# Four chunks in two alternating lanes, 64x64 value blocks, and expert gates by DMA and GpSimd

### What does this kernel compute?

```python
x += tanh(g) * attn_a0(ln(x), ctx)   # 16 heads of 8, bias, mask, softmax
x += tanh(g) * moe_f0(ln(x))         # 8 experts of 256, each takes its top 16 tokens of a sequence
x += tanh(g) * attn_a1(ln(x), ctx)   # 16 heads of 64, causal softmax
x += tanh(g) * int8_f1(ln(x))        # rounded to int8 by row, one 128x128 matmul
x += tanh(g) * attn_a2(ln(x), ctx)   # 16 heads of 8, masked, relu(s)**2 / sum
x += tanh(g) * moe_f2(ln(x))         # below
x += tanh(g) * attn_a3(ln(x), ctx)   # 16 heads of 8, softmax
x += tanh(g) * fp4_f3(ln(x))         # gate, up, down of 512, inputs rounded to 4 bits

# moe_f2: every expert is computed for every token, then weighted by a gate that is mostly 0
shared = gelu(x @ ws1 + bs1) @ ws2 + bs2
for e in range(31):
    routed += gates[e][..., None] * (gelu(x @ We1[e] + Be1[e]) @ We2[e] + Be2[e])
return shared + routed + x
```

### What was edited?

The whole program is rewritten around four chunks of 512 tokens. Chunks 0 and 2 run in lane a and chunks 1 and 3 in lane b. Each lane has its own arena and four of the eight PSUM banks; x stays in SBUF for all four. Each chunk is cut into 96 parts, and every engine has one fixed program in which parts of the two lanes alternate, lane b 8 parts behind. Nothing loops and the engines no longer meet. The setup that rounds the weights of f3 becomes five parts between the first ones of lane a.

```diff
-TILES = 8
-NT = TILES * 128
-ITERS = TOKENS // NT
+CHUNKS = 4
+T = 4
+N = T * 128
+SLOTS = {"a0": 12, "f0": 10, "a1": 22, "f1": 2, "a2": 10, "f2": 22, "a3": 11, "f3": 7}
+PARTS = sum(SLOTS.values())
+LATE_PARTS = 5
+LAG = 8
...
+        A_FIRST = LAG
+        order = ["A"]
+        for i in range(LATE_PARTS):
+            order += ["C", "A"]
+        order += ["A"] * (A_FIRST - len([o for o in order if o == "A"]))
+        parts = {"A": 2 * PARTS - A_FIRST, "B": 2 * PARTS}
+        while parts["A"] or parts["B"]:
+            for o in "AB":
+                if parts[o]:
+                    order.append(o)
+                    parts[o] -= 1
+
+        def run(chunk, late):
+            def lane(l):
+                for c in range(l, CHUNKS, 2):
+                    yield from chunk(c)
+            going = {"A": lane(0), "B": lane(1), "C": late()}
+            for o in order:
+                next(going[o])
```

A softmax attention (a0, a3) is then a loop of parts, here on TensorE. The value matmuls have become 64x64 blocks, four to a pair of heads, of 9 columns each (8 values and the sum):

```diff
-                    for hh in range(8):
-                        i = mm(bank[6][:, 36 * hh:36 * hh + 36], pT[:, t % 2, 128 * hh:128 * hh + 128],
-                               vals[:, t, hh, :, :].rearrange("p b c -> p (b c)"), start=True, stop=True)
...
+                BLOCKS = ((0, 0), (1, 1), (0, 1), (1, 0))
+                def values(t):
+                    vt = L.vals[:, 144 * t:144 * t + 144].rearrange("p (h n) -> p h n", n=9)
+                    for h in range(8):
+                        for b, p in BLOCKS:
+                            rows = slice(64 * b, 64 * b + 64)
+                            i = mm(bank[2 + b][64 * p:64 * p + 64, 9 * h:9 * h + 9], L.pT[rows, 128 * h + 64 * p:128 * h + 64 * p + 64],
+                                   vt[rows, 8 * p + h, :], start=True, stop=True)
+                def soft_attention(layer, w):
+                    for k in range(T + 3):
+                        if k >= 3:
+                            pe.wait_ge(*at("pT", layer, k - 2))
+                            if k == 3:
+                                pe.wait_ge(*at("v_rd", layer, 1))
+                            values(k - 3)
+                        if k < T:
+                            if k >= 1:
+                                pe.wait_ge(*at("s_rd" if layer == "a0" else "lgt", layer, k))
+                            scores(k)
+                        if 2 <= k <= T + 1:
+                            pe.wait_ge(*at("exp", layer, k - 1))
+                            if k >= 3:
+                                pe.wait_ge(*at("o_rd", layer, k - 2))
+                            turn_probs(k - 2)
+                        yield
```

In f2 the gates go to DRAM once for each chunk and come back broadcast over the partitions, two experts to a transfer (SyncE), and GpSimd multiplies in place of VectorE. Part s of TensorE does the down matmuls of pair s - 4 and the up matmuls of pair s - 1:

```diff
-                    v.tensor_tensor(hg[:, n % 4, :], bank[2 + n % 2][:, :], hb[:, n % 4, :], ALU.mult).then_inc(W["f2_gated"], 1)
-                    mm(bank[2 + n % 2][:, :], sel[:, e:e + 1].to_broadcast([96, 128]), g3T[0:96, 512 * g:512 * g + 512], start=True, stop=True).then_inc(W["f2_gbc"], 1)
...
+                def spread(i):
+                    if i >= 3:
+                        sp.wait_ge(*at("gated", "f2", 2 * (i - 3) + 2))
+                    r = 2 * (i % 3)
+                    sp.dma_start(L.gbc[:, r:r + 2, :], L.gscr[2 * i:2 * i + 2, :].unsqueeze(0).to_broadcast([128, 2, N])).then_inc(L.sem[f"gbc{i % 3}"], 16)
...
+                for i in range(PAIRS):
+                    pool.wait_ge(*at(f"gbc{i % 3}", "f2", 16 * (i // 3 + 1)))
+                    for e in (2 * i, 2 * i + 1):
+                        pool.wait_ge(*at("act", "f2", e + 1))
+                        pool.tensor_tensor(L.hb[:, e % 6, :], L.hb[:, e % 6, :], L.gbc[:, e % 6, :], ALU.mult).then_inc(L.sem["gated"], 1)
+                    yield
...
+                    if s >= 4:
+                        for e in (2 * s - 8, 2 * s - 7):
+                            pe.wait_ge(*at("gated", "f2", e + 1))
+                            mm(bank[3], wd2[:, e, :], L.hb[:, e % 6, :], start=e == 0, stop=False).then_inc(sem["down"], 1)
+                    if s <= PAIRS:
+                        for e in (2 * s - 2, 2 * s - 1):
+                            if e >= 2:
+                                pe.wait_ge(*at("act", "f2", e - 1))
+                            mm(bank[e % 2], wu2[:, e, :], L.xnT[:, :], start=True, stop=True).then_inc(sem["up"], 1)
```

More of the change, by code:

```diff
@@ L255, in network @@
+        lanes = [make_lane(l) for l in range(2)]
+        view = lanes[1].view
         gw_raw = view(4 * 128, restart=True).rearrange("p (c n) -> p c n", c=4)
@@ L329, in network, with counts, at @@
-        DIAG = [(0, 0), (2, 1), (1, 0), (3, 1), (0, 1), (2, 0), (1, 1), (3, 0)]
-        DIAG2 = [(0, 0), (1, 1), (2, 0), (3, 1), (0, 1), (1, 0), (2, 1), (3, 0)]
+        wa = view(512)
+        wp = view(512)
+        wsm = view(8 * 64).rearrange("p (a n) -> p a n", a=8)
+        def counts(c):
+            L = lanes[c % 2]
+            def at(name, layer, k):
+                per = EVENTS[name]
+                before = sum(per.get(n, 0) for n in LAYERS[:LAYERS.index(layer)])
+                return L.sem[name], (c // 2) * sum(per.values()) + before + k
+            return at
@@ new lines, in network @@
+        order += ["A"] * (A_FIRST - len([o for o in order if o == "A"]))
[12 more added lines that the diff above has]
+                next(going[o])
+            for g in going.values():
+                for _ in g:
+                    raise AssertionError("an engine's program has more parts than the order")
@@ new lines, in load_masks, with load_x @@
+            def load_masks(c):
+                L = lanes[c % 2]
+                if c >= 2:
+                    sp.wait_ge(*x_before(c, "a0"))
+                for half in range(2):
+                    rows = slice(64 * half, 64 * half + 64)
+                    sp.dma_start(L.m0[rows, :], A["mask0"][:, N * c:N * c + N]).then_inc(S0[f"m_in{c}"], 16)
+                    sp.dma_start(L.m2[rows, :], A["mask2"][:, N * c:N * c + N]).then_inc(S0[f"m_in{c}"], 16)
+            def load_x(c):
+                sp.dma_start(x[:, T * c:T * c + T, :], A["x"].rearrange("(t p) d -> p t d", p=128)[:, T * c:T * c + T, :]).then_inc(S0[f"x_in{c}"], 16)
@@ L376, in _, with late @@
+            def late():
+                for _ in range(LATE_PARTS):
+                    yield
+            run(chunk, late)
+            sp.wait_ge(S0["x_out"], 16 * CHUNKS)
         @block.gpsimd
@@ new lines, in _ @@
+            s = Chain(dve, S0["setup_dve"])
+            def link0(i):
+                s(i)
+                s.wait()
+            dve.wait_ge(S0["tanh_g"], 1)
+            s(v.tensor_copy(ident_bf[:, :], ident[:, :]))
+            s(v.tensor_scalar(hm8[:, :], hmask[:, :], RS8, None, ALU.mult))
+            for row, col in ((0, 0), (1, 3)):
+                s(v.tensor_scalar(bo[:, row, :], bo[:, row, :], tg[:, col:col + 1], None, ALU.mult))
+            r0 = lanes[0].ring
+            s(v.tensor_scalar(r0[:, 0, 0:512], bias0[:, :], 0.0, CLAMP, ALU.max, ALU.min))
@@ L752, in link, with chunk @@
+            def chunk(c):
+                L, at = lanes[c % 2], counts(c)
+                sem, bank = L.sem, L.bank
+                d = Chain(dve, S0[f"dve{c}"])
+                xc = x[:, T * c:T * c + T, :]
+                xf = xc.rearrange("p t n -> p (t n)")
+                xnf = L.xn[:, :, :].rearrange("p t n -> p (t n)")
+                small = L.small
                 def link(i):
@@ new lines, in norm, with residual @@
+                        link(v.scalar_tensor_tensor(L.nr[:, :], L.nr[:, :], -0.5, L.ve[:, :], ALU.mult, ALU.mult))
+                        link(v.scalar_tensor_tensor(new, L.nr[:, :], 1.5, now, ALU.add, ALU.mult))
+                    for t in range(T):
+                        i = v.tensor_scalar(L.xn[:, t, :], xc[:, t, :], L.mv[:, t, 0:1], L.rstd[:, 0, t:t + 1], ALU.subtract, ALU.mult)
+                    i.then_inc(sem["xn"], 1)
+                def residual(layer, source, col):
+                    dve.wait_ge(*at("y_ps", layer, 1))
+                    v.scalar_tensor_tensor(xf, source, col, xf, ALU.mult, ALU.add).then_inc(sem["x"], 1)
@@ new lines, in chunk @@
+                yield
+                dve.wait_ge(*at("xb", "a0", 1))
+                residual("a0", bank[3], tg[:, 0:1])
+                norm(at("x", "a0", 1))
+                yield
+                yield
+                dve.wait_ge(*at("router", "f0", 1))
+                r3 = [L.rt[:, i, :].rearrange("p (t e) -> p t e", e=E0) for i in range(3)]
+                lgt = bank[1][:, 0:TE].rearrange("p (t e) -> p t e", e=E0)
+                def per_tile(a, n):
+                    return a.unsqueeze(2).to_broadcast([128, T, n])
@@ L956, in weigh @@
+                for u in range(2):
+                    dve.wait_ge(*at("down", "f0", u + 1))
+                    v.tensor_copy(L.yT[:, :, 4 * u:4 * u + 4, :].rearrange("p b e j -> p e b j"),
+                                  bank[3 * (1 - u)].rearrange("p (e b j) -> p e b j", e=4, j=J0)).then_inc(sem["dn_sb"], 1)
+                yield
+                yield
```

(191 more changed lines are left out.)

2209 lines of the change are left out of this document (1006 added, 1203 removed).

### Where does the old version spend its time?

How to read it: one execution, slowest core, us unless ns; L and a number is a source line. 1 busy time by engine, 2 the same in 40 slices (tenths; PEclk the granted TensorE clock), 3 DMA queues, 4 the chain that set the end, 5 groups by cost and what they waited for, 6 DMA issues and landing times.

```text
span 1333.7 us, 16814 instructions
## 1 busy us (share of the span) xinstructions
PE 938.7 (70%) x6523; PEld 628.4 (47%) x6523; DVE 766.0 (57%) x1945; ACT 443.2 (33%) x730; POOL 55.2 (4%) x52
## 2 busy tenths in 40 slices
PE   0567598875868999783224777878668699988622
PEld 0246476663663444471112656667447444446411
DVE  7995447347144333669869843663643433357687
ACT  0422155432513333431112303543353233344211
POOL 5000000000400000000000000000023000000000
PEclk9766599987569999785556756998965799998755
DMA  8200000000000000000020000000000000000000
GB/s 273 101 1 1 1 0 2 2 1 1 1 1 0 0 0 1 0 1 0 0 67 1 1 0 0 1 2 2 1 1 1 1 0 0 0 1 1 0 0 16
DMA packets 9910, 16.27 MB, mean 12 GB/s; under 512 B 2370, under 2 KB 7555, under 8 KB 9315
## 3 DMA queue, kind: packets, MB, share of 16 engines
q0 software_dynamic: 1920, 9.25, 1.8%
q1 hardware_dynamic: 7186, 5.11, 1.5%
q10 hardware_dynamic: 720, 0.79, 0.2%
HBM read 14.09 MB, written 1.05 MB: 11 GB/s over the span
## 4 chain that ended last, share of the span: by engine, by line
PE 53%; DVE 35%; ACT 6%; issue 5%; DMA 1%; SPq 0%; DVEq 0%; POOL 0%; ACTq 0%
PE bank L1518 8%; PE bank L1501 8%; PE bank L1197 7%; PE bank L1356 4%; PE bank L1397 3%; PE bank L1226 2%; PE bank L1525 2%; PE bank L1189 2%; PE bank L1351 2%; DVE lg L902 2%; PE bank L1242 1%; DVE lg L894 1%; PE bank L1310 1%; DVE xn L780 1%; DVE small L905 1%
## 5 line engine op out<-in xcount | busy, mean ns | idle before, releaser
L1074 DVE TENSOR_TENSOR arena<-bank,arena 128x512 f32<-128x512 f32 x128 | 88.3, 691 | 160.1 <-ACT arena L641 150.4
L1197 PE MATMUL bank<-arena,pT 128*128 128x36 f32 x768 | 134.1, 344 | 44.8 <-DVE arena L815 40.8
L1197 PEld LDWEIGHTS bank<-arena,pT 128*128 128x128 f32 x768 | 129.5, 263 | 64.6 <-issue 60.7
L641 ACT ACTIVATE arena<-bank,bu 128x512 f32<-128x512 f32 x128 | 87.7, 687 | 160.6 <-PE bank L1501 160.6
L1501 PE MATMUL bank<-xnT,wu 128*128 128x512 f32 x256 | 134.4, 610 | 0.5 <-ACT arena L641 0.5
L1518 PE MATMUL bank<-arena,wd 128*128 128x512 f32 x256 | 131.3, 593 | 2.1 <-DVE arena L1074 2.1
L1189 PE MATMUL bank<-ident,ex 128*128 128x128 f32 x384 | 63.3, 318 | 39.0 <-ACT ex L489 16.2
L1501 PEld LDWEIGHTS bank<-xnT,wu 128*128 128x128 f32 x256 | 49.3, 194 | 64.7 <-issue 60.4
L418 POOL TENSOR_TENSOR ex<-lg,mask 128x1024 f32<-128x1024 f32 x16 | 37.6, 2350 | 955.8 <-ACT lg L622 955.8
L1189 PEld LDWEIGHTS bank<-ident,ex 128*128 128x128 f32 x384 | 52.5, 169 | 51.2 <-ACT ex L489 34.4
L489 ACT ACTIVATE ex<-lg 128x1024 f32<-128x1024 f32 x32 | 33.8, 1057 | 119.6 <-DVE lg L906 90.1
(11 more groups left out here) (288 smaller groups left out, 1649.1 us busy)
## 6 DMA issues: line engine op xcount, KB each, us to landing
wu<-in_wu POOLq DMA_DIRECT2D x1, 1984.0 KB, 15.3
wd<-in_wd POOLq DMA_DIRECT2D x1, 1984.0 KB, 17.9
x<-in_x SPq DMA_DIRECT2D x2, 512.0 KB, 6.3
ctxT<-in_ctxT SPq DMA_DIRECT2D x2, 512.0 KB, 9.0
mask<-in_mask SPq DMA_DIRECT2D x4, 256.0 KB, 6.9
w1f<-in_w1f POOLq DMA_DIRECT2D x1, 1024.0 KB, 6.0
w2f<-in_w2f POOLq DMA_DIRECT2D x1, 1024.0 KB, 7.9
out<-x SPq DMA_DIRECT2D x2, 512.0 KB, 3.2
```

The source lines that it names most:

```text
L641: act.activation(hb[:, n % 4, :], bank[n % 2][:, :], ACT.Gelu, bias=bu2[:, e:e + 1]).then_inc(W["f2_gelu"], 1)
L1074: v.tensor_tensor(hg[:, n % 4, :], bank[2 + n % 2][:, :], hb[:, n % 4, :], ALU.mult).then_inc(W["f2_gated"], 1)
L1197: i = mm(bank[6][:, 36 * hh:36 * hh + 36], pT[:, t % 2, 128 * hh:128 * hh + 128], vals[:, t, hh, :, :].rearrange("p b c -> p (b c)"), star ...
```

### What were the times without the change?

| | |
|---|---|
| median of 3 runs | 1334.17 us |
| profiled execution | span 1333.7 us |
| TensorE matmul busy | 938.7 us (70%) |
| TensorE weight load busy | 628.4 us (47%) |
| VectorE busy | 766.0 us (57%) |
| ScalarE busy | 443.2 us (33%) |
| GpSimd busy | 55.2 us (4%) |
| instructions | 16814 |
| chain that ended last | TensorE 53%, VectorE 35%, ScalarE 6%, issue 5% |

### What happened to the run time?

The kernel now needs 10.0% less time.

The changed kernel takes 1199.51 us, the median of 4 runs (1197.43 to 1206.56), against 1334.88 us before: a ratio of 0.900, with a 95% interval of 0.897 to 0.903, or 135 us.

What follows compares the result with a forecast made beforehand. Neither TensorE nor VectorE was taken to bound the old kernel: they take turns. The larger engine per block, about 1020 us, plus setup 50 us and layer-end waits 100 us gave 1170 us, range 1060 to 1280.

Steps and rivals of the forecast that it cites:

- TensorE falls to about 800 us: Whole kernel: gate broadcasts (48.5 us), value matmuls (78 us) and bias matmuls (15 us) go, leaving TensorE about 800 us.
- VectorE falls to about 665 us: Whole kernel: gate multiplications (88 us) and smaller work (about 15 us) leave VectorE, which keeps about 665 us.
- GpSimd hides behind f2's matmuls: In f2, 128 gate multiplications cost GpSimd 150 us, less than the 265 us of up and down matmuls beside them.
- The larger of the two engines in each block, about 1020 us, and 150 us for setup and layer ends: Larger engine per block of eight parts, lanes overlapped: about 1020 us; setup 50 us, waits at 32 layer ends 100 us.
- The clock may be higher with fewer gaps: Clock was 0.60 of full speed in the thin stretch with f1 and a2; fewer gaps may raise it; no size given.
- The way to a slower kernel: a wait in one lane stops the other, 1400 us: Fixed order: a waiting part stops both lanes; about 200 two-part steps costing 7 us each give 1400 us; slower 0.08.

### Why was the prediction right?

The forecast was 1170 us (1060 to 1280), faster; the kernel takes 1199.5 us.

**The main cause.** The gain of 135 us is TensorE work taken away and waits filled by the other lane, in shares of about the same size. The two large pieces of work are worth 57 us, or 52 when each kernel is set against the kernel before measured beside it: with the old 128x128 value matmuls and matmuls of the size of the gate broadcasts put back into the changed kernel, it took 1257.0 us. The other 78 us, against 1334.9 us before, stay without them. They are not the lanes alone. The smaller edits took away the one-row bias matmuls (14.7 us) and 14.5 us of the score blocks of a1, and no run prices them. If they paid as the value matmuls did, about 70% of busy time, they are some 20 us (an estimate), and some 58 us are left for the lanes and all else, the 14 us included that TensorE waited for the next tokens' ctx between the two passes of the old order.

The alternation itself is worth 388 us: with the same instructions and one lane after the other the kernel took 1587.4 us, and TensorE stood idle for 646 us of it, against 388 us when the lanes alternate. But most of that pays for a loss. One lane after the other, the new program is 252 us slower than the old order, although it has less work. The old order had overlapped 8 tiles within a layer; whether the loss comes from the shorter chunks, from the fixed parts or from the lower clock was not taken apart.

**TensorE falls to about 800 us.** It fell to 810.6, but in part by luck. The value matmuls were put at 56 us, scaled from a row of a1 that took 18.3 ns a record, and took 70.7, 23.0 ns a record. All of the a1 row ran at full clock, and 1408 of the 3072 records of the value blocks at half of it. The gate broadcasts were taken off with their whole row, 48.5 us, but leaving them out of the old order took only 25 us off TensorE. What made up for both was not in the sum: the score blocks of a1 (14.5 us) and the output projections (some 18 us by their rows).

**VectorE falls to about 665 us.** It fell to 667.5. But its largest term, the gate multiplications, did not bring time. With the gate multiplications back on VectorE (745.8 us busy) the kernel took 1192.3 us, 7 us less than with them on GpSimd. In f2 TensorE was 96% busy and VectorE 13%, so VectorE had the room, and GpSimd takes 1.27 us for what VectorE does in about 0.7.

**GpSimd hides behind f2's matmuls.** Said at 150 us beside 265; it took 159 beside 255, and TensorE waited 9 us for it. The overlap was right; that the move cost nothing was not, if the 7 us are taken as they stand.

**The larger of the two engines in each block, about 1020 us, and 150 us for setup and layer ends.** The two together came out small by about 30 us. The blocks were the right ones: VectorE paces f3 beside a0, TensorE paces f2. The errors, though, were larger and went opposite ways. In stretches of 50 us of the changed kernel, about the length of eight steps of two parts, the larger of the two engines was busy 965 us in all (982 in stretches of 24 us, 929 in stretches of 96), not 1020, and the time that it left open was some 234 us, not 150. So the waits are the term that was too small, by about 84 us. They sit not only at layer ends: in the 100 us of f3 beside a0 the engine that paces, VectorE, is busy 82%. That the sum was off by only 30 us is luck in part. How the 234 us divide between setup, layer ends and the rest was not measured.

**The clock may be higher with fewer gaps.** The mean hardly moved against the kernel before, 0.785 against 0.781. The mechanism shows when the lanes are taken apart. With the lanes one after the other the granted clock was 0.678 and TensorE was busy 939.4 us with the very matmuls that take 810.6 us when the lanes alternate. These 129 us of busy time are a third of the 388 us that the alternation is worth. The value matmuls of a2 have a median of 252 ns in the serial order, at a granted clock of 0.50, with TensorE busy 14.6 of 23 us, and of 200 ns beside the other lane, mostly at 1.0. The two levels are 1.2 and 2.4 GHz. The Trainium skill says in "TensorE: Matmul & The Clock Gate", section "What's actually happening", that the clock is set by how busy the engine has been recently. The traces agree with it.

**The way to a slower kernel: a wait in one lane stops the other, 1400 us.** It did not come. The fixed order holds steps of two parts to 6 us on average (1199 over some 200).

**The tempting reading.** TensorE was idle 395 us before and 388 after, as if only its work had shrunk. If so, work put back would cost its whole busy time. With the value matmuls and the matmuls of the broadcasts' size back, TensorE was busy 74 us more, which would be 1273 us; the kernel took 1257.0. It is the value matmuls that don't pay in full: in the changed kernel 52 us of busy time were 36 us of time, and in the old order, with value blocks in four quadrants for five of eight tiles, 38 us were 26 us. The broadcasts lie in f2, where TensorE is 96% busy, and pay nearly all: 22.5 us of busy time were 21 us in the changed kernel, 25.3 us were 24.5 us in the old order. The idle total also hides that the new program has more waits to fill: with its lanes one after the other TensorE is idle 646 us.

### What carries over to other kernels?

Before cutting work into smaller chunks that alternate, price the chunks one after another: here that was 252 us slower than the old order, and the alternation had to earn it back first. Then place the lanes so that stretches bound by different engines meet. Work taken off an engine pays in nearly all of its busy time where that engine is full (f2 here) and in about 70% in the attention layers here, where it waits in between; count the engine's total, as a row's own busy time can be twice what the engine loses. Don't move work off an engine that has room at that stage to a slower one.

### What did the runs show of the hardware that was not expected?

The score blocks of a1, 64x64 with 64 columns, 1024 records in both kernels, fell from 32.9 to 18.4 us when neighbours were moved from two quadrants to four. In two quadrants the value blocks brought nothing over 128x128 weights with 36 columns (136.1 against 134.1 us).

The start times in the traces show why. One round through the quadrants takes a median of 58 ns at a granted clock of 1.0 and 107 ns at 0.5, with one record in each quadrant. It takes the same whether it has two records (the scores of a1 in the kernel before, and the value blocks there in two quadrants) or four (both in the changed kernel), and with 9 columns as with 64. One record of the 128x128 matmuls with 36 columns takes 112 or 213 ns.

The Trainium skill gives a floor of about 25 ns from one matmul's start to the next in "TensorE: Matmul & The Clock Gate", section "Wait — 56ns, not 53.3ns?". That section doesn't speak of blocks in different quadrants, and for them the traces differ: within a round the records of the a1 blocks start 7 ns apart (median), and over whole rounds one starts every 15 ns at full clock. For such blocks the measurement decides.
